# Summing the search's tallies in slices of 30 columns, and adding them over the partitions with half-precision products

**Profile.** One profiled execution on the slowest core, in us unless ns is written; L12 is line 12 of the kernel. 1 busy time (PEld: TensorE's weight loads), 2 busy tenths in 40 slices (PEclk: granted clock), 3 DMA queues, 4 the chain that ended last, 5 costly groups with the idle time before them and its releaser, 6 DMA issues.

```text
span 592.9 us, 12156 instructions
## 1 busy us (share of the span) xinstructions
PE 417.0 (70%) x4006; PEld 332.9 (56%) x4006; DVE 405.5 (68%) x1614; ACT 292.1 (49%) x560; POOL 300.1 (51%) x213
## 2 busy tenths in 40 slices
PE   6898888999888888899434433200399989996910
PEld 5786788966777788865222222100266657775700
DVE  4877977799588977799565588812877768746100
ACT  2787840066699740067655500110278668685400
POOL 0467840048587740058000017774536688788774
PEclk9999999999999999999555555555599999997965
DMA  8679607599978316699899801111102345453322
GB/s 166 134 194 279 145 14 162 127 250 258 209 155 144 70 27 154 164 293 264 256 381 314 275 4 44 49 51 31 34 27 77 64 71 77 72 70 37 32 27 22
DMA packets 86117, 77.45 MB, mean 131 GB/s; under 512 B 15022, under 2 KB 82930, under 8 KB 85810
## 3 DMA queue, kind: packets, MB, share of 16 engines
q1 hardware_dynamic: 68674, 64.52, 41.7%
q0 software_dynamic: 10368, 8.40, 9.9%
q10 hardware_dynamic: 7024, 3.89, 2.8%
HBM read 52.27 MB, written 39.39 MB: 155 GB/s over the span
## 4 chain that ended last, share of the span: by engine, by line
PE 34%; DVE 18%; issue 16%; POOL 12%; DMA 10%; ACT 6%; another core or an unknown queue 2%; SPq 1%; ACTq 1%; DVEq 0%; POOLq 0%
POOL out L1851 9%; PE banks L1007 7%; PE banks L1034 5%; PE banks L933 4%; DMA xin<-in_x 4%; PE banks L1044 3%; PE banks L1077 3%; PE banks L1147 3%; PE banks L1160 2%; ACT xn L684 2%; DMA ring<-toeplitz 2%; PE banks L919 2%; DVE xn L1527 2%; DVE place L1628 1%
## 5 line engine op out<-in xcount | busy, mean ns | idle before, releaser
L1837 POOL DMA_INDIRECT hid<-kept,index x64 | 66.3, 1036 | 103.6 <-DVE index L1632 85.0
L1228 DVE BATCH_NORM_STATS2 stats<-hid 120x6 f32<-120x128 f32 (+1 forms) x512 | 104.9, 278 | 16.8 <-ACT hid L675 16.4
L1851 POOL DMA_INDIRECT out<-hid,index x56 | 88.9, 1587 | 26.0 <-issue 15.8
L933 PE MATMUL banks<-const,xt 128*120 128x128 f32 x512 | 72.7, 287 | 11.3 <-ACT xt L670 10.8
L779 ACT ACTIVATE xt<-banks 128x480 f32<-128x480 f32 x64 | 36.3, 571 | 86.4 <-PE banks L1034 85.2
L933 PEld LDWEIGHTS banks<-const,xt 128*120 128x120 f32 x512 | 62.8, 189 | 19.8 <-ACT xt L670 13.7
L1759 POOL TENSOR_TENSOR small<-small,powers 120x16 f32<-120x16 f32 (+2 forms) x18 | 47.9, 2661 | 43.9 <-DVE small L1246 43.9
L1827 POOL TENSOR_TENSOR small<-small,powers 120x16 f32<-120x16 f32 x15 | 43.2, 2900 | 42.2 <-DVE small L1246 36.9
L1007 PE MATMUL banks<-xn,ring 122*120 122x128 f32 x512 | 59.3, 276 | 7.2 <-DMA xn<-s 3.0
L1160 PEld LDWEIGHTS banks<-w_ring,xn 128*128 128x128 f32 x512 | 60.5, 196 | 4.5 <-issue 4.5
L1007 PEld LDWEIGHTS banks<-xn,ring 122*120 122x120 f32 x512 | 57.7, 189 | 8.7 <-issue 7.6
(11 more groups left out here) (220 smaller groups left out, 697.1 us busy)
## 6 DMA issues: line engine op xcount, KB each, us to landing
kept<-out SPq DMA_DIRECT2D x1, 15008.0 KB, 51.4
xin<-in_x SPq DMA_DIRECT2D x28, 480.0 KB, 6.8
out<-hid SPq DMA_DIRECT2D x14, 960.0 KB, 11.1
w_ring<-in_L_ffn_W SPq DMA_DIRECT2D x16, 256.0 KB
ring<-toeplitz SPq DMA_DIRECT2D x32, 112.5 KB
toeplitz<-ring SPq DMA_DIRECT2D x6, 545.0 KB, 10.6
out<-hid SPq DMA_DIRECT2D x2, 784.0 KB
xin<-in_x SPq DMA_DIRECT2D x4, 384.0 KB
```

Of the source, the lines that this page charges most:

```text
L933: mm = pe.matmul(banks[0:L, 2 + n % 4, i * D:(i + 1) * D], xt[:, n % 2, i, :], cut["basis_t"], start=True, stop=True)
L1228: ins = dve.bn_stats(stats[:, slot, b, :], hid[:, bass.ds(c * HB + b, 1), :].rearrange("p a k -> p (a k)"))
L1837: pool.indirect_dma_start(found[:, n, :], None, kept, bass.IndirectOffsetOnAxis(ap=index[:, n:n + 1], axis=0)).then_inc(found_in[e], 16)
L1851: pool.indirect_dma_start(rows, at_rows, adds[:, n, :], None, compute_op=ALU.add, oob_is_err=True, bounds_check=ROWS * FRAMES - 1).then_in ...
```

**Old kernel.**

| | us |
|---|---|
| median of 3 runs | 597.65 |
| lowest and highest of them | 594.77, 598.14 |
| the profiled execution: its own time | 594.67 |
| its span, first to last instruction | 592.9 |
| the search in it, first mark to last trial | 285.0 to 340.8 |

**Computes.**

```python
logits = x_flat @ Wr
probs = jax.nn.softmax(logits, axis=0)
vals, idx = jax.lax.top_k(probs.T, C)     # C = 1024 frames for each of 8 experts
selected = x_flat[idx]
h = jax.nn.gelu(einsum(selected, W1) + b1)
out_e = einsum(h, W2) + b2
output = zeros.at[idx].add(vals * out_e)
```

**Patch.** The tallies are summed in eight slices of 30 columns instead of two of 120, so that each sum is a whole number of at most 1920, and `counts` becomes half precision: columns 0 to 3 are the slices of the first threshold, 4 to 7 those of the second, 8 is ScalarE's count (a multiple of 4, at most 7680). The one single-precision product of three columns becomes five half-precision ones: one with ScalarE's column, and four that accumulate a slice of either threshold. The two waits ahead of them change places; both still stand in front of the first product.

```diff
+SLICES = 4
-        counts = sb("counts", [P, 4])
+        counts = sb("counts", [P, 2 * SLICES + 2], F16)
...
-                    act.activation(counts[:, 2:3], sc[:, 7:8], ACT.Identity, scale=0.5 * TIMES, bias=sc[:, 6:7]
+                    act.activation(counts[:, 2 * SLICES:2 * SLICES + 1], sc[:, 7:8], ACT.Identity, scale=0.5 * TIMES, bias=sc[:, 6:7]
...
+                    pe.wait_ge(count_act, i + (FIRST_ROUNDS * phase + 1))
                     pe.wait_ge(count_ready, i + (FIRST_ROUNDS * phase + 1))
-                    pe.wait_ge(count_act, i + (FIRST_ROUNDS * phase + 1))
-                    pe.matmul(banks[:, 4, 2 * TALLY:2 * TALLY + 3], cut["group"], counts[:, 0:3],
-                              start=True, stop=True).then_inc(count_spread, 1)
+                    pe.matmul(banks[:, 4, 2 * TALLY + 2:2 * TALLY + 3], half["group"],
+                              counts[:, 2 * SLICES:2 * SLICES + 1], start=True, stop=True)
+                    for n in range(SLICES):
+                        mm = pe.matmul(banks[:, 4, 2 * TALLY:2 * TALLY + 2], half["group"],
+                                       counts[:, n:2 * SLICES:SLICES], start=n == 0, stop=n == SLICES - 1)
+                    mm.then_inc(count_spread, 1)
...
-                    dve.tensor_reduce(counts[:, 0:2], banks[:, 4, 0:2 * TALLY].rearrange("p (t n) -> p t n", t=2),
-                                      AX.X, ALU.add).then_inc(count_ready, 1)
+                    with nc.allow_low_precision(reason="whole numbers of at most 1920"):
+                        dve.tensor_reduce(counts[:, 0:2 * SLICES],
+                                          banks[:, 4, 0:2 * TALLY].rearrange("p (t n) -> p t n", t=2 * SLICES),
+                                          AX.X, ALU.add).then_inc(count_ready, 1)
```

**Estimate beforehand.** No engine was taken to be busy throughout; the search's ring of waits, run 13 times, bounds the stretch changed. -3.7 + 0.05 = -3.65 us takes the median from 597.65 to 594.0 us, range 590.5 to 598.5.

**Outcome.** The edit saved 0.52% of the run time.

The changed kernel takes 592.83 us (median of 20 runs, 588.81 to 599.59), the kernel before 596.43 in the runs beside it (20 runs, 593.93 to 599.17). The ratio is 0.9948, with a 95% interval of 0.993 to 0.9966: 3.1 us less, between 2.0 and 4.2, or 0.52%. This ratio, like those further down, leaves out the slow runs, more than 1.5% above the fastest of the same kernel (3 of the changed kernel's 20), and is not the quotient of the two medians, which are 3.6 us apart. The forecast was 3.65 us less.

What follows compares the result with a forecast made beforehand.

Steps and rivals of the forecast that it cites:

- the ring of a round: Search: each engine waits for the one before, 13 rounds of 3.96 us; VectorE's wait for the product is 0.79 us each.
- Five half-precision products: TensorE in the search: first load to last product end falls from 0.59 to 0.31 us a round, 3.7 us less in all.
- the estimate of 599.1: Search products: five loads in a row at some 107 ns each, 0.70 us with the last product, 1.4 us more than before.
- The first rival: Search products: half-precision weight loads follow one another without overlap, 3.8 us more in 13 rounds, 601.4 us; chance 6%.
- Eight sums: VectorE's reduction in the search: six more sums cost 4 ns a round, 0.05 us in 13 rounds.
- The rival of dear slices: VectorE's reduction: at 23 ns for each further sum it takes back half the gain, 1.8 us, giving 595.8 us; chance 7%.
- ScalarE in half precision: ScalarE's count in the search: written in half precision it stays off the ring, being 0.14 us ahead; 0 us.
- The waits change places: TensorE's two waits before the first load: the later, VectorE's, decides in either order; 0 us.
- More instructions in TensorE's loop: End of TensorE's loop turn: a few more instructions are covered by VectorE's comparison and trial.
- What is behind the search: VectorE's lists and the first gather start 3.7 us earlier; the copy to `kept` still lands ahead of that gather.
- the rival that the idle times of VectorE take the gain back: Behind the search: two unexplained idle times, 13.06 and 10.13 us, grow by what the search gives back; 597.7 us, chance 24%.

Runs made afterwards that it cites:

- the old order of waits: The changed kernel with TensorE's two waits put back in the order of the kernel before; ratio to the kernel before 0.9909, search 52.1 us.
- the early column: The changed kernel with ScalarE's product ahead of the wait for VectorE, sums in PSUM bank 3; ratios to the kernel before 0.9894 and, again, 0.9924.
- the swapped kernel before: The kernel before with only TensorE's two waits swapped, single precision kept; ratio to the kernel before 1.0014, search 56.7 us.
- the eight slices: The changed kernel with eight slices of 15 columns per threshold instead of four of 30, nine products a round; ratio to the kernel before 0.9981.

**Why the prediction was right, and where it was off.**

**The bound.** Right: the ring of a round sets the search, and VectorE's wait for the products is what the change shortens. The window of the search became shorter by 2.91 us and the wait by 2.9; nothing else on the ring moved.

**Five half-precision products.** Right: 0.31 us from first load to last end, and 0.29 with the waits as before. The four products behind the search were a good measure, and the waiting engine a good check of them: 0.39 us forecast for the first round, 0.39 measured once the waits stood as before. The rule of the Trainium skill that was weighed there (TensorE: Matmul & The Clock Gate, "LDWEIGHTS (loading the stationary operand)") gives the length of one load, and the trace agrees with it: 0.10 us against 107 ns. It was the reading of this length as the pace of five loads that fails: they follow each other at 0.025 to 0.03 us, and the estimate of 599.1 that rests on it was not met. The first rival, loads that don't overlap, falls with it.

**Eight sums.** Forecast 4 ns a round more, measured about 1 ns for eight and for sixteen alike. The rival of dear slices falls.

**ScalarE in half precision.** 297 ns instead of 295: nothing.

**The waits change places.** This is the step that was mis-sized. The prediction put it at 0 us, because both still stand before the first load and "the later of them, VectorE's, decides", and compared the load's delay with two waits (0.05 us) to that with one (0.05). The comparison was sound for the order of before and said nothing on the other one. Measured: the delay goes from 0.05 to 0.11 or 0.12 us, VectorE's idle time by 0.9 us, in both precisions (10.3 to 11.2, 6.5 to 7.4). The rows of the order showed the exchange ahead of time, in the order of the names in the bracket. What the prediction left out is that the wait which is not carried by the product is an instruction of 51 ns, which costs nothing when it waits for the early engine and its length when it waits for the late one. With this term the sum is -3.7 + 0.9 = -2.8 us, against 2.9 in the search and 3.1 (2.0 to 4.2) in the runs.

**More instructions in TensorE's loop.** No cost was seen: the wait of the marks' products on VectorE is 25.7 us, 13 times, before and after.

**What is behind the search.** The forecast that the gain reaches the end holds as far as the runs can tell. A gain that is lost would be a ratio of 1, and the interval of the changed kernel, up to 0.9966, leaves that out. The search's difference divided by 596 makes for a ratio of 0.995, 0.994, 0.993, 1.0014 and 0.9975 for the changed kernel, the old order of waits, the early column, the swapped kernel before and the eight slices, and each lies in its kernel's interval, that of the old order at its edge. Against the rival that the idle times of VectorE take the gain back, two kernels on the same chip speak best, the old order of waits and the kernel before with the waits swapped; their searches take 52.1 and 56.7 us. Their lists with long idle times ahead, the tenth to the twelfth, first for the old order (L1629 and L1622 are the first instruction of a list in these two):

```profile
389.40 0.66 DVE L1629 TENSOR_TENSOR xin<-banks,const 128x480 f32<-128x480 f32 x1 [5.05 <-remote]
...
401.30 0.66 DVE L1629 TENSOR_TENSOR xin<-banks,const 128x480 f32<-128x480 f32 x1 [10.14 <-issue]
...
415.98 0.66 DVE L1629 TENSOR_TENSOR xin<-banks,const 128x480 f32<-128x480 f32 x1 [12.92 <-remote]
```

```profile
388.86 0.66 DVE L1622 TENSOR_TENSOR xin<-banks,const 128x480 f32<-128x480 f32 x1 [5.00 <-remote]
...
400.75 0.66 DVE L1622 TENSOR_TENSOR xin<-banks,const 128x480 f32<-128x480 f32 x1 [10.14 <-remote]
...
415.45 0.66 DVE L1622 TENSOR_TENSOR xin<-banks,const 128x480 f32<-128x480 f32 x1 [12.94 <-remote]
```

The idle times are 28.1 us together in both, as in the other two profiles from that chip, though the search is 4.6 us longer in one. They did not grow with what the search gave back.

**The number.** 594.0 was forecast for the median. It came to 592.83, because the kernel before itself had a median of 596.43 over 20 runs, not the 597.65 of the first three: that is 1.2 us, the whole difference. That the two medians lie 3.6 us apart, just what was forecast, is luck, since the search gave 2.9 and the mis-sized step was left out.

**What to carry to other kernels.**

A short wait that stands in a loop is priced from the nearest row of the same shape and checked at the engine that waits for it; that was good to 0.02 us here. Where a product waits for two semaphores, look which of them it carries itself, and which stands by itself ahead of it: the one that comes last should be carried by the product, or each should be carried by a product of its own. The other way cost 0.07 us here each time; in these kernels the wait that is written first is the one that is carried. And work that only needs the operand that is ready early can go under the wait for the late one, which brought the idle time from 6.5 to 6.2 us here.

**What the runs showed of the hardware.**

A wait that TensorE's product does not carry is an instruction of 51 ns; behind the engine that comes last it moves the load from 0.05 to 0.11 or 0.12 us behind that engine's end.

In a reduction of 240 columns of PSUM the number of sums costs next to nothing: it takes 407 ns with 2 sums in single precision, and 408 with 2, 8 and 16 in half precision.

Behind the search VectorE is idle for 22.5 to 28.1 us in every profile taken here, in two or three pieces ahead of the tenth, eleventh and in some profiles the twelfth list, with no engine's work or wait that the profile connects to it. The pieces change from profile to profile (10.15 and 13.70; 10.28 and 12.25; 5.05, 10.14 and 12.92), but neither with the length of the search nor with 24 more instructions in front. Their sum goes with the chip rather than with the kernel: 28.1 us in all four profiles from one chip, 22.5 to 23.3 in the four from another. At 4% of the span it is more than the 10.3 us of waiting that this change works on, and its cause was not found.
